# Four value tiles accumulated at once while the opening's operands land, with the layer norm's scaling on GpSimd

## The edit

v's weights now land in pairs with the context chunks, ahead of k's. For the four v tiles of the first batch row, a new function goes chunk by chunk over all tiles, so four banks accumulate together, with dummy products behind each of the first three chunks; only the last chunk is done tile by tile. The first k job comes behind v. The scaling of x moves from VectorE to GpSimd, the first eight jobs use all eight banks, the second k job has a staging tile of its own, and some subtractions change engine. Two more dummy products stand at the start and nine between the chunks.

```diff
--- before.py
+++ after.py
@@ -97,12 +97,11 @@
 
 
 def startup():
-    out = [split("ctx", 0, 0), split("k", 0)] + [split("ctx", 0, d) for d in range(1, DT)]
-    out += [split("v", 0, d) for d in range(DT)]
-    out += [job("k", 0), ("stats", 0, 0), job("v", 0, 0, 0), ("stats", 0, 1), ("apply", 0, 0), split("q", 0),
-            job("v", 0, 0, 1), ("apply", 0, 1), ("stats", 0, 2), ("stats", 0, 3), split("k", 1),
-            job("x", 0, 0), job("v", 0, 0, 2), ("apply", 0, 2), ("apply", 0, 3), split("ctx", 1, 0), job("x", 0, 1),
-            job("v", 0, 0, 3), job("x", 0, 2), job("x", 0, 3), split("ctx", 1, 1), job("k", 1),
+    out = [split(name, 0, d) for d in range(DT) for name in ("ctx", "v")]
+    out += [("stats", 0, 0), ("apply", 0, 0), ("stats", 0, 1), ("apply", 0, 1), split("k", 0), ("stats", 0, 2),
+            job("v", 0, 0, 0), job("v", 0, 0, 1), ("apply", 0, 2), ("stats", 0, 3), ("apply", 0, 3),
+            job("v", 0, 0, 2), job("v", 0, 0, 3), split("k", 1), job("k", 0), split("q", 0), job("x", 0, 0), job("x", 0, 1),
+            split("ctx", 1, 0), job("x", 0, 2), job("x", 0, 3), split("ctx", 1, 1), job("k", 1),
             split("ctx", 1, 2), job("q", 0), split("ctx", 1, 3), ("stats", 1, 0), split("q", 1), ("stats", 1, 1),
             job("v", 1, 0, 0), ("apply", 1, 0), ("stats", 1, 2), job("v", 1, 0, 1), ("apply", 1, 1), ("stats", 1, 3),
             job("q", 1), ("apply", 1, 2)]
@@ -159,10 +158,11 @@
 FIRST_STAGE = 10
 RING = 3
 
-BY_VECTOR = [c for n, c in enumerate(CHUNKS[:15]) if n not in (6, 8, 9, 10, 12)]
+BY_VECTOR = [c for n, c in enumerate(CHUNKS[:15]) if n not in (5, 7, 8, 9, 10, 12)]
 BY_POOL = [c for c in CHUNKS if c not in BY_VECTOR]
 HEADS_BY_POOL = [(0, 0), (0, 1)]
-WARM_UP = 5
+WARM_UP = 7
+KEEP_WARM = (4, 3, 2, 0)
 PROJECTED = {None: range(PAIRS), 0: range(PAIRS // 2), 1: range(PAIRS // 2, PAIRS),
              2: range(PAIRS // 2, PAIRS - 2), 3: range(PAIRS - 2, PAIRS)}
 LAST_COLUMNS = [slice(n * D // 2, (n + 1) * D // 2) for n in range(2)]
@@ -212,7 +212,9 @@
 
 
 START_JOBS = len([u for u in PARTS_OF_PLAN[0] if u[0] == "job"])
-BANK_OF = [n % 4 if n < START_JOBS else n % 2 for n in range(len(JOBS))]
+JOB0, JOB1, OUT0, OUT1, SCORE0, SCORE1, TR0, TR1 = range(8)
+START_BANKS = [JOB0, JOB1, OUT0, OUT1, SCORE0, TR0, TR1, SCORE1] + [n % 4 for n in range(START_JOBS - 8)]
+BANK_OF = [START_BANKS[n] if n < START_JOBS else n % 2 for n in range(len(JOBS))]
 
 
 def weights_for(name, s):
@@ -287,6 +289,7 @@
         k_lo = at("k_lo", 207 * KB + 512, [P, 2, 2, N], F32R)
         q_parts = at("q_parts", X1 + 12 * KB, [P, 2, N], F32R)
         k_hi = at("k_hi", X1 + 22 * KB, [P, N], F32R)
+        second_k_hi = at("second_k_hi", X1 + 8 * KB, [P, N], F32R)
 
         first_stage = at("first_stage", 144 * KB, [P, FIRST_STAGE, 512])
         second_x = at("second_x", 144 * KB, [P, TILES, D])
@@ -379,7 +382,7 @@
             return {"q": wq, "k": wk, "o": wo, "mk": mix_w["k"], "mr": mix_w["r"], "mv": mix_w["v"]}[kind][i]
 
         def job_bank(what):
-            return (job_ps + out_ps)[BANK_OF[JOBS.index(what)]]
+            return (job_ps + out_ps + score_ps + tr_ps)[BANK_OF[JOBS.index(what)]]
 
         def job_parts(what):
 
@@ -390,8 +393,11 @@
             if what[0] == "v":
                 b, _, t = what[1:]
                 return [v[b][:, t, :, a, :] for a in (HI, LO)], job_bank(what)[:, :].rearrange("p (h d) -> p h d", h=VH)
-            dst = [q_parts[:, a, :] for a in (HI, LO)] if what[0] == "q" else [k_hi[:, :], None]
+            dst = [q_parts[:, a, :] for a in (HI, LO)] if what[0] == "q" else [k_hi_of(what[1])[:, :], None]
             return dst, job_bank(what)[:, :]
+
+        def k_hi_of(s):
+            return second_k_hi if s == 1 else k_hi
 
         def of_head(h):
             return slice(h * HEAD, (h + 1) * HEAD)
@@ -453,7 +459,7 @@
                 for h in range(2):
                     for to in range(2):
                         sp.dma_start(k_twice[to * HEAD:(to + 1) * HEAD, s % 2, h, :].bitcast(F32),
-                                     k_hi[h * HEAD:(h + 1) * HEAD, :].bitcast(F32)).then_inc(k_doubled, 16)
+                                     k_hi_of(s)[h * HEAD:(h + 1) * HEAD, :].bitcast(F32)).then_inc(k_doubled, 16)
 
             def load_heads(b, t):
                 n = TILES * b + t
@@ -474,10 +480,10 @@
                              heads_of(s).rearrange("p (t n) -> p t n", n=P)).then_inc(stored[SPILLED.index(s) % 2], 16)
 
 
-            for c in range(9):
+            for c in range(2 * DT):
                 load_chunk(c)
             load_x(0)
-            for c in range(9, FIRST_STAGE + RING):
+            for c in range(2 * DT, FIRST_STAGE + RING):
                 load_chunk(c)
             load_x(1)
             double_k(0)
@@ -487,8 +493,8 @@
                 sp.dma_start(tanh_g[:, i:i + 1], g.rearrange("(a n) -> a n", a=1).to_broadcast([P, 1])).then_inc(small_loaded, 16)
             for c in range(FIRST_STAGE + RING, IN_START):
                 load_chunk(c)
+            double_k(1)
             stack_q(0)
-            double_k(1)
             stack_q(1)
             loads = {}
             for c in range(IN_START, len(CHUNKS)):
@@ -559,25 +565,42 @@
                 pair, b = STEPS[s]
                 bank = job_bank(what)
                 src = xT[b] if name == "q" else ctxT[b]
-                first = name == "k" and s == 0
                 if half != 1:
                     bank_free(what)
-                    if not first:
-                        pe.wait_ge(*split_done(weights_for(name, s)))
+                    pe.wait_ge(*split_done(weights_for(name, s)))
                     if name == "q":
                         pe.wait_ge(job_done, job_value(("x", b, TILES - 1)))
                 order = [(d, a, c) for d in range(DT) for a, c in PRODUCTS]
                 count = len(order)
                 for n in {None: range(count), 0: range(count // 2), 1: range(count // 2, count)}[half]:
                     d, a, c = order[n]
-                    if first and (a, c) == (HI, HI):
-                        pe.wait_ge(split_hi, max(CHUNKS.index(chunk) for chunk in (("ctx", b, d), weights_for(name, s))) + 1)
-                    elif first:
-                        pe.wait_ge(*split_done(("ctx", b, d) if c == LO else weights_for(name, s)))
                     last = pe.matmul(bank[:, :], wqk[:, pair % 2, "qk".index(name), a, d, :], src[:, c, d, :],
                                      start=n == 0, stop=n == count - 1)
                 if half != 0:
                     last.then_inc(job_full, 1)
+
+            def spin(times):
+
+                for n in range(times):
+                    pe.matmul(tr_ps[0][:, 0:P], ident[:, :], ident[:, :], start=True, stop=True)
+
+            def project_v_first():
+
+                tiles = range(TILES)
+                for d in range(DT):
+                    for at_once in ([tiles] if d < DT - 1 else [[t] for t in tiles]):
+                        for a, c in ((HI, HI), (LO, HI), (HI, LO)):
+                            if (a, c) == (HI, HI):
+                                pe.wait_ge(split_hi, CHUNKS.index(("v", 0, d)) + 1)
+                            else:
+                                pe.wait_ge(*split_done(("ctx", 0, d) if a == LO else ("v", 0, d)))
+                            for t in at_once:
+                                last = pe.matmul(job_bank(("v", 0, 0, t))[:, :], ctxT[0][:, a, d, t * P:(t + 1) * P],
+                                                 wv_p[:, c, d, :], start=d == 0 and (a, c) == (HI, HI),
+                                                 stop=d == DT - 1 and (a, c) == (HI, LO))
+                        if d == DT - 1:
+                            last.then_inc(job_full, 1)
+                    spin(KEEP_WARM[d])
 
             def project_v(what):
 
@@ -595,6 +618,7 @@
             def scores(s, i):
                 if (s, i) == (0, 0):
                     pe.wait_ge(other_rows_zero, 2)
+                    pe.wait_ge(job_done, job_value(("k", 1)))
                 if i == 0:
                     pe.wait_ge(q_stacked, 64 * (s + 1))
                     pe.wait_ge(k_doubled, 64 * (s + 1))
@@ -618,6 +642,8 @@
                     m = 6 * s + 2 * g + h
                     if m >= 2:
                         pe.wait_ge(tr_done, m - 1)
+                    else:
+                        pe.wait_ge(job_done, START_JOBS)
                     pe.wait_ge(normed, 8 * s + 2 * q + h + 1)
                     for j in range(n):
                         last = pe.transpose(tr_ps[h][:, j * P:(j + 1) * P],
@@ -716,13 +742,16 @@
 
             pe.wait_ge(const_done, 3)
 
-            for n in range(WARM_UP):
-                pe.matmul(tr_ps[0][:, 0:P], ident[:, :], ident[:, :], start=True, stop=True)
+            spin(WARM_UP)
             for kind, *what in PLAN:
                 if kind == "job":
                     which, half = what
                     if which[0] == "x":
```

(27 more changed lines are left out.)

## The computation

```python
def layer(x, ctx):                        # x, ctx: 16 x 512 x 512, float32
    q = heads(layernorm(x) @ Wq)          # 16 heads of 64
    k, v = heads(ctx @ Wk), heads(ctx @ Wv)
    s = where(|i - j| > 128, -inf, q @ k.T / 8)
    x = x + tanh(g_xattn) * (merge(softmax(s) @ v) @ Wo)
    n = layernorm(x); p = n shifted by one position
    r = sigmoid((mu_r * n + (1 - mu_r) * p) @ W_r.T)
    h = square(relu((mu_k * n + (1 - mu_k) * p) @ W_k.T))
    return x + tanh(g_ffn) * (r * (h @ W_v.T))
```

## Baseline

| what | value |
|---|---|
| time, median of three runs | 384.91 us |
| the profiled execution's own time | 385.16 us |
| its span, slowest core (core 7) | 382.7 us |
| spans of the eight cores | 380.4 to 382.7 us |
| mean granted TensorE clock of a core | 0.991 to 1.000 (core 7: 0.995, core 0: 1.000) |
| busy on core 7: TensorE, VectorE, ScalarE, GpSimd | 97%, 73%, 62%, 41% of the span |
| TensorE in the first 60 us | 53.37 us busy |
| the five dummy products at the start | from 2.40 to 4.90 us |
| first product of k, first of v | 5.34 us, 12.58 us |

### One profiled run, no edit

The page is one execution under the profiler, slowest core; times in us unless marked ns, Lnnn a source line. Parts: engine busy times, 40 slices in busy tenths (PEclk is TensorE's granted clock), DMA queues, the critical chain, the costliest instruction groups (busy, mean ns, idle before and its releaser), DMA issues.

```text
span 382.7 us, 6233 instructions; the slowest of 8 cores (380.4 to 382.7 us)
## 1 busy us (share of the span) xinstructions
PE 370.3 (97%) x1974; PEld 315.3 (82%) x1974; DVE 277.8 (73%) x685; ACT 235.6 (62%) x563; POOL 157.5 (41%) x220
## 2 busy tenths in 40 slices
PE   6799999999999999999999999999999999999996
PEld 4577887999889898888889988877887888888885
DVE  5587867877987788547387779766879987589514
ACT  4444457888798876655478887986656443733410
POOL 1341324364446543423206653775555456160000
PEclk9899999999999999999999999999999999999999
DMA  7954544547545665243323556385168011002002
GB/s 174 320 149 117 126 94 95 104 102 175 154 99 161 175 165 134 67 104 84 83 61 100 143 153 176 78 243 152 27 174 242 26 29 27 2 0 82 29 0 110
DMA packets 29423, 43.40 MB, mean 113 GB/s; under 512 B 4176, under 2 KB 10576, under 8 KB 29392
## 3 DMA queue, kind: packets, MB, share of 16 engines
q1 hardware_dynamic: 29392, 43.01, 43.0%
HBM read 20.98 MB, written 5.24 MB: 69 GB/s over the span
## 4 chain that ended last, share of the span: by engine, by line
PE 78%; DVE 10%; ACT 4%; POOL 3%; DMA 2%; issue 2%; SPq 1%; DVEq 0%; POOLq 0%
PE job L577 17%; PE job L664 9%; PE score L672 9%; PE out L672 8%; PE job L591 8%; PE out L646 8%; PE tr L623 7%; PE score L609 4%; PE score L612 4%; PE out L591 2%; DMA first_stage<-wv 2%; DVE pT L973 2%; DVE probs L960 2%; ACT probs L805 1%; POOL wo_second_parts L1139 1%
## 5 line engine op out<-in xcount | busy, mean ns | idle before, releaser
L1158 POOL TENSOR_SCALAR probs<-probs,inv_sums 128x256 f32<-128x256 f32 (+1 forms) x128 | 67.4, 539 | 121.7 <-DVE inv_sums L967 121.7
L805 ACT ACTIVATE probs<-probs,neg_max 128x256 f32<-128x256 f32 (+1 forms) x128 | 70.8, 558 | 15.2 <-DVE neg_max L960 14.8
L973 DVE TENSOR_TENSOR pT<-tr,pT 128x512 fp32r<-128x512 f32 (+1 forms) x96 | 53.0, 593 | 9.7 <-ACT pT L817 8.5
L960 DVE CUSTOM_DVE_ANT_0 probs<-score,band 128x256 f32<-128x256 f32 (+1 forms) x128 | 57.1, 482 | 2.7 <-PE score L612 1.8
L577 PE MATMUL job<-ctxT,wqk 128*128 128x512 f32 x192 | 53.3, 412 | 1.5 <-DVE xT L935 0.5
L817 ACT ACTIVATE pT<-tr 128x512 fp32r<-128x512 f32 (+1 forms) x96 | 45.4, 520 | 14.9 <-PE tr L623 14.5
L577 PE MATMUL job<-xT,wqk 128*128 128x512 f32 x180 | 47.2, 399 | 0.0
L623 PE MATMUL tr<-ident,probs 128*128 128x128 f32 x320 | 44.0, 274 | 0.3 <-DVE pT L973 0.2
L646 PE MATMUL out<-pT,v 128*128 128x256 f32 (+3 forms) x256 | 42.4, 308 | 0.0
L577 PEld LDWEIGHTS job<-ctxT,wqk 128*128 128x128 f32 x192 | 33.9, 190 | 9.5 <-DVE ctxT L924 1.6
L623 PEld LDWEIGHTS tr<-ident,probs 128*128 128x128 f32 x320 | 36.6, 140 | 4.2 <-DVE pT L973 1.1
(11 more groups left out here) (134 smaller groups left out, 626.0 us busy)
## 6 DMA issues: line engine op xcount, KB each, us to landing
k_twice<-k_hi SPq DMA_DIRECT2D x64, 128.0 KB, 3.5
q_stack<-q_parts SPq DMA_DIRECT2D x64, 128.0 KB, 2.3
heads<-out_sb SPq DMA_DIRECT2D x12, 256.0 KB, 4.5
heads_raw<-heads SPq DMA_DIRECT2D x8, 384.0 KB, 5.1
ring<-wk SPq DMA_DIRECT2D x9, 256.0 KB, 4.7
ring<-wq SPq DMA_DIRECT2D x9, 256.0 KB, 3.7
x<-x SPq DMA_DIRECT2D x8, 256.0 KB, 8.0
ring<-wo SPq DMA_DIRECT2D x8, 256.0 KB, 3.9
```

Of the source, the lines that this page charges most:

```text
L805: act.activation(probs[:, h, score_span(i)], probs[:, h, score_span(i)], ACT.Exp, bias=neg_max[:, c:c + 1], scale=-1.0, accum_out=sums[:, ...
L960: nc.vector.tensor_tensor_reduce(out=probs[:, h, score_span(i)], in0=score_ps[h][:, 0:n], in1=band[:, at_key:at_key + n], scale=-(HEAD ** ...
L973: dve.tensor_tensor(pT[:, h, LO, first:first + n, :], tr_ps[h][:, 0:n * P].rearrange("p (n m) -> p n m", m=P), pT[:, h, HI, first:first + ...
L1158: pool.tensor_scalar(probs[:, h, score_span(i)], probs[:, h, score_span(i)], inv_sums[:, c:c + 1], 1.0, ALU.mult, ALU.mult).then_inc(norme ...
```

## Timing with the edit

New time over old: 1.0101, so slower.

The changed kernel is slower: 388.78 us (median of six executions, 387.14 to 390.81) against 384.68 us before (six, 384.1 to 385.6), a ratio of 1.0101 with a 95% interval of 1.0079 to 1.0123. The profiled execution took 387.14 us, its slowest core (core 6) spans 385.4 us, the eight cores 383.4 to 385.4. It is the fastest of the six: in the others the slowest core spans 386.6 to 389.0 us, and no trace shows where they lose more. Executions in which a whole die ran at a lower clock are left out of the times further down; three kernels had only one other, marked "one execution", and for two of these (v's weights contiguous, alone and with the short scaling) the trace is of a left-out execution, of which TensorE is read on cores at full clock.

A forecast was written before the change was run, and what follows sets the result against it. TensorE waiting for data at half clock in the opening was taken as the bound; filling those waits ends the first q job at 31.2 us instead of 34.49, so 384.9 - 2.9 = 382.0 us, 8 in 10 between 380.2 and 384.6.

The forecast's parts named there:

- k's low part: Opening, before the first k job: the low part of k's weights comes from GpSimd near 20 us, about when v ends.
- 31.2 was forecast: End of the first q job: 36 products, 16 transposes and about 0.4 us of waits after v, against 34.49 us before.
- Data should not bind, since the eight chunks have landed by about 13.5 us: Opening, v's products: weight and context chunks arrive early enough that TensorE does not wait for data.
- what the opening gains reach the end: After the opening: TensorE runs nearly gapless from about 30 us, so about 3 us gained early should stay gained.
- 0.4 was allowed in all: Between v's end and the end of the first q job: about 0.4 us of TensorE waits.
- 19.7 forecast: End of v: start at 5.9 us, 10.9 us of products, about 2.2 of dummies, some 0.7 of waiting.
- the 0.7 us of waits: During v's products in the opening: some 0.7 us in which TensorE waits.
- The named way to the other side: Opening: late x, GpSimd's norms keep k waiting 4 us, clock fall costs 1.7 more; 387.7 us; slower given 0.10.

## Review

### Why the prediction was wrong

**The main cause.** The forecast was 382.0 us, faster by 2.9; the kernel took 388.78 us instead of 384.68, slower by 1.0%. GpSimd's scaling of a tile of x, with a mean and a reciprocal root per partition, takes 2.08 us, and eight of them stand in GpSimd's queue ahead of subtractions and of tiles that TensorE needs. With the operation cut to one operand per partition (0.69 us; it leaves out the subtraction of the mean), in the same place and order, the kernel took 385.8 us: the ratio to before falls from 1.0101 to 1.0022, about 3.0 of the 3.9 us. Moved to GpSimd alone, in the old order, the scaling costs 5.5 us (ratio 1.0143).

The second cause is that v's first chunk of weights lands late on half of the cores. With v's weights laid out contiguously, which mends that, and the scaling as changed, the kernel took 387.1 us (one execution); with the short scaling as well 382.18 us (one execution), 6.6 us less than the change and more than the two savings added up, since each delay hides part of the other. This last kernel has the new order, its dummy products and its later loads, and is faster than before: the order itself is not what costs.

**The step that failed.** The forecast let k's low part come from GpSimd near 20 us, with two scalings at 0.92 us each ahead of it. The 0.92 was taken from a scaling of the same shape with one operand per partition and a constant; it is not the same operation. At 2.08 us the subtraction ended at 21.78 us. TensorE, done with v at 19.86 us, waited 2.0 us, its clock fell to half, and k's twelve products took 4.61 us (2.88 to 3.06 on the other cores). The first q job ended at 34.80 us on the slowest core, where 31.2 was forecast and 34.49 had been measured before: all that was gained was lost again, and later waits, 0.9 us for the second row's tiles on GpSimd and 1.0 us for its context among them, made 2.99 us by the first attention step.

**A second step that failed.** "Data should not bind, since the eight chunks have landed by about 13.5 us" looked at the last chunk (converted at 12.15 us) and not at the first. In the old order the first products need k's chunk, converted at 4.04 to 4.76 us on all cores; now they need v's, which on half of the cores came at 6.76 to 7.12 us. There TensorE waited 1.8 to 2.2 us at once and ran v at half clock until about 10.5 to 12 us. The forecast read one core and took its arrivals for all; the slowest of eight decides. In the traced execution of the change these cores span 384.0 to 384.6 us, a little less than the slowest; with the short scaling they are the slowest, 382.4 to 385.1 us where the others span 379.1 to 380.0. With v's weights laid out contiguously the chunk was there at 4.11 to 4.91 us on all cores.

**That 382.18 us equals the forecast does not save it.** The layout alone makes the old kernel faster too, 383.33 us (ratio 0.9958). Against that, the new opening with both delays removed gains about 1.2 us and not 2.9. The forecast also let what the opening gains reach the end, and put nothing on waits behind the first q job. That job ended even earlier than forecast in this kernel, at 30.35 us (core 3), with 0.8 us of wait for the turned x ahead of it where 0.4 was allowed in all; but behind it TensorE waited 0.8 to 2.2 us (six cores) for the second row's context, whose last loads the queue sends only behind k's copies, and k now comes behind v.

**What was right.** v ended at 19.86 us on the slowest core, 19.7 forecast, in part by luck: it started 0.7 us later than reckoned, at 6.59 us, and then had none of the 0.7 us of waits, and the nine dummy products took 1.8 us where 2.2 was estimated. The stretch from 10 to 15 us was full at full clock there. The named way to the other side, GpSimd's chain keeping k waiting and the clock falling in the gap, is what happened, with 2.0 us of wait instead of 4 and about 1.6 us for the clock (1.7 named), and through the length of the scaling: x itself came earlier (its first statistics start at 13.55 us, before at 16.13).

**Why giving the scaling back does not mend it.** With VectorE scaling x again and the rest kept the kernel took 388.2 us. VectorE, serving its queue in order, finished the turned x 2.2 to 2.8 us after TensorE wanted it on seven of eight cores, and v's first chunk was late as before. With contiguous weights as well it took 384.16 us (one execution), with 2.2 us of that wait still there on the slowest core. So about 4 us went with the late chunk, and the path through VectorE explains only the 2 us or so between this and the 382.18 us of the short scaling on GpSimd.

Open is how much the late chunk costs in the changed kernel by itself (387.1 us with the layout alone, one execution, against 388.78), where the changed kernel's other five executions lose up to 3.6 us more in span than the traced one, and why half of a 4 KB row lands later than a contiguous chunk; no run separates these. Nor does one tell whether the scaling's length comes from the second operand or from the subtraction that goes with it.

### What to carry to other kernels

Price a moved operation by a row with the same operands, not the same shape: subtracting one operand per partition and multiplying by another took three times as long here as multiplying by one and a constant. When a reordering makes a transfer the first that anything waits for, read its landing on every core, since the slowest core sets the time. And put two delays that run side by side away together before judging either: removing one shows the other.

### What the runs showed of the hardware

GpSimd's scaling of 128 x 512 float32 took 2.08 us with two operands per partition (subtract, multiply), 0.69 us with one operand and the constant 1 (two multiplications); VectorE's with two took 0.54 us a tile for the second row and 0.54 to 0.90 us for the first (kernel before, core 7). The Trainium skill, "GPSIMD Engine Reference", section "4.1 Engine selection", calls an elementwise operation of one input roughly line-rate on GpSimd; the 0.69 us against VectorE's 0.54 goes with that, the 2.08 us does not.

The same 256 KB were converted, right after landing, about 2 to 3 us later on half of the cores when each of its 128 runs of 2 KB was half of a 4 KB row than when the chunk was contiguous (6.76 to 7.12 us against 4.11 to 4.91). The Trainium skill, "DMA: Bandwidth & Descriptors", section "Latency and other measured facts", reports copies slowed by large powers of two as row pitch and advises to pad the pitch or to lay tiles out contiguously; its pitches are far larger (512 KiB and more). Here the contiguous layout helped at a pitch of 4 KB; no run shows the mechanism.

A mean clock of 1.000 on a core is no proof that it never fell: core 3 in the kernel with the short scaling ran products at 0.42 us for about 4 us, where full clock gives 0.23, with the granted clock shown as 1.00. A wait of TensorE can cost more than its length: behind waits of 2.0 to 2.8 us some cores ran the next twelve products at half clock, in 4.4 to 4.6 us instead of 2.9 to 3.1, and others with the same wait did not.
